# Two small float32 products of a graph network's edge stage, made as float32r products of split operands

## The chip, the cores and the metric

The kernel runs on one core of one Trainium2 chip. The time is device microseconds of one execution; the figure compared is the median of several runs. The profile is one further execution, recorded by the hardware profiler.

## The reference

50000 nodes carry 256 float32 features. 25000 edges, sorted by destination, carry a source, a destination and three attributes. The result is two graph layers one behind the other, each with a residual and a layer norm:

```python
# layer 0: attention over 8 heads, h = x @ W[h]; e = leaky_relu(a_s[src] + a_d[dst]); softmax per destination
# layer 1: graph convolution with edge weights
t = silu(edge_attr @ W1 + b1)          # 3 -> 128
w = sigmoid((t @ W2 + b2)[:, 0])       # 128 -> 1
deg = segment_sum(concat([w, ones]), col)
norm = dinv[row] * ew * dinv[col]
out = segment_sum((h @ Wc)[row] * norm[:, None], col) + bc
```

The change touches only how `t` and `w` are computed: two small products, one with an inner size of 3 and one with an inner size of 128 and a single result, for each of 25088 edges (25000 padded).

## The kernel before

The program is written by hand for each engine: every engine has its own list of instructions and waits on semaphores. It runs in five stages. The first, the edge stage, is the one that the change touches most.

**The edge stage** handles 512 edges and 1024 nodes in a turn, 49 turns in all. `pipeline` (L42) writes the turns out for each engine, the middle ones as a loop; each engine's order of work inside a turn is fixed by the order of its calls. GpSimd gathers the rows of the sources and destinations (L279). VectorE subtracts them (`df`, L438). TensorE transposes the differences (L542) and later the destination rows (L558), ScalarE copies them out of PSUM and VectorE takes the rest, so that a float32 number becomes a pair (`d_hi`, `d_lo`, `x_hi`, `x_lo`) of float32r numbers. Eight float32r products (L574 to L578) then give the attention scores. Interleaved with this run four groups of node tiles, i = 0 to 3: transposes (L519), `xn_hi` on ScalarE (L600), `xn_lo` on VectorE (L443), twelve products (L531 to L533), and the node rows `nrow` on VectorE (L453), which add a bias and empty the two banks that the next group's products write. ScalarE squares the node rows for the norm (L609).

**The edge weights** lie in the same turns. SP loads three rows of 512 attributes into `attr` (L320). TensorE makes the product with `w1_sb` in float32 into bank 2 (L552), ScalarE applies Silu with bias b1 into `hid` (L634), TensorE makes the product with `w2_col` in float32 into row 0 of the same bank (L564), VectorE adds b2 into `pre` (L475), and SP stores it to `edge_pre` (L331).

**The order on each engine in a turn** is: TensorE: transposes of `df`, node transposes 0, node products 3 of the turn before, L552, node transposes 1, node products 0, transposes of the destination rows, node transposes 2, node products 1, L564, node transposes 3, node products 2, the scores. ScalarE: `d_t`, `xn_hi` 0, `d_hi`, the scores `sc` of the turn before, `xn_hi` 1, Silu, two squares of the turn before, `x_hi` (two), `xn_hi` 2, two squares, `xn_hi` 3, four squares. VectorE: `xn_lo` 0, node rows 3 of the turn before, `xn_lo` 1, `d_lo`, node rows 0, `x_lo` (two), `xn_lo` 2, node rows 1, then `df` of the next turn, indices, `pre`, `xn_lo` 3, node rows 2.

**The head of the stage** loads the weights over SP's queue (L288 to L295): indices, attention vectors, W, the gates, `bias_bc`, `dseg`, then the first node rows. ScalarE's queue loads w1, b1, w2, b2 (L586). VectorE waits for these four, for the indices and for constants (L479 to L481) before it copies the first indices, which lets GpSimd gather. In its fourth turn it prepares the weights (L429 to L431).

**The second stage**, a softmax over segments, first loads the four blocks of scores and then `edge_pre` as `wpre` (L735 to L739). VectorE adds the score halves (L852) and runs scans; ScalarE applies the exponential to `wpre` (L796). The third to fifth stages aggregate, normalise and run the convolution; the change does not touch them.

Of the kernel before, what the change touches and what calls it, by code (L numbers as in the profile page):

```python
# [6 lines left out]
FP32 = mybir.dt.float32  # L7
FP32R = mybir.dt.float32r
# [6 lines left out]
P = 128  # L15
# [71 lines left out]
def build(nc, x, edge_index_cols, edge_dst_cols, edge_next_cols, dst_runs, edge_attr_t,  # L87
# [5 lines left out]
    edge_pre = nc.dram_tensor("edge_pre", (1, EP), FP32).ap()  # L93
# [6 lines left out]
    with ctx:  # L100
        def sb(name, shape, dt=FP32, stack=ctx):
            return stack.enter_context(nc.sbuf_tensor(name, shape, dt))
# [3 lines left out]
        def sem(name):  # L106
            used.append(nc.alloc_semaphore(name))
            return used[-1]
# [24 lines left out]
        w1_sb = sb("w1_sb", [3, P])  # L133
        b1_col = sb("b1_col", [P, 1])
        w2_col = sb("w2_col", [P, 1])
        b2_one = sb("b2_one", [1, 1])
# [48 lines left out]
        a_tsb = sem("a_tsb")  # L185
        a_wps = sem("a_wps")
        a_pre = sem("a_pre")
# [12 lines left out]
        with ExitStack() as ph:  # L200
# [3 lines left out]
            att_rows = sb("att_rows", [4 * H, P], stack=ph)  # L204
# [15 lines left out]
            attr = sb("attr", [3, 2, BLK], stack=ph)  # L220
            hid = sb("hid", [P, BLK], stack=ph)
            sc = sb("sc", [4 * H, 2, BLK], stack=ph)
            pre = sb("pre", [1, 2, BLK], stack=ph)
# [4 lines left out]
            squares = sb("squares_a", [P, 2, D], stack=ph)  # L228

            w_t = sb("w_t", [P, H, 4 * P], stack=ph)  # L230
            bias_bc = sb("bias_bc", [P, H * D], stack=ph)
# [7 lines left out]
            for h in range(H):  # L239
                w_loads.append((gate_rows[h * K:(h + 1) * K, :], gate_weights[h:h + 1].partition_broadcast(K)))  # L240
            att_loads = [
                (att_rows[0:2 * H, :], att_src.rearrange("h (c p) -> (h c) p", p=P)),
                (att_rows[2 * H:4 * H, :], att_dst.rearrange("h (c p) -> (h c) p", p=P)),
# [3 lines left out]
                (w2_col[:, :], W2), (b2_one[:, :], b2.rearrange("(p o) -> p o", o=1)),  # L247
# [10 lines left out]
            with nc.Block() as block:  # L258
# [28 lines left out]
                def _(sp):  # L287
                    sp.dma_start(idx_cols[:, :, :], edge_index_cols.rearrange("p (b c) -> p b c", b=EB)).then_inc(s_idx, 16)  # L288
                    for to, of in att_loads:
                        sp.dma_start(to, of).then_inc(s_attload, 16)  # L290
                    for to, of in w_loads:
                        sp.dma_start(to, of).then_inc(s_wmat, 16)
                    sp.dma_start(bias_bc[:, :], bias_gat.rearrange("h d -> (h d)").partition_broadcast(P)).then_inc(s_bload, 16)
# [54 lines left out]
                def _(dve):  # L348
# [107 lines left out]
                    def first(b, s, q):  # L456
# [7 lines left out]
                        node_rows_out(b, s, q, 0)  # L464
                        dve.wait_ge(a_xhi, b + 1)
# [15 lines left out]
                    dve.wait_ge(s_const, 7)  # L481
                    pipeline(dve, EB, SL, SL, [(SL + 1, first), (SL, diff), (0, indices), (SL + 1, second)])
# [3 lines left out]
                def _(pe):  # L486
                    pe.wait_ge(s_const, 5)
                    pe.wait_ge(s_attload, 16 * len(att_loads))
                    nc.tensor.transpose(bank[2][:, 0:4 * H], att_rows[:, :], ident[0:4 * H, 0:4 * H]).then_inc(s_att_ps, 1)
# [20 lines left out]
                    pe.wait_ge(s_mlpload, 16 * len(mlp_loads))  # L510
# [25 lines left out]
                    def turn(b, s, q):  # L536
# [15 lines left out]
                        nc.tensor.matmul(bank[2][:, :], w1_sb[:, :], attr[:, s % 2, :], start=True, stop=True).then_inc(a_zps, 1)  # L552
# [10 lines left out]
                        pe.wait_ge(a_tsb, b + 1)  # L563
                        nc.tensor.matmul(bank[2][0:1, :], w2_col[:, :], hid[:, :], start=True, stop=True).then_inc(a_wps, 1)  # L564
# [19 lines left out]
                def _(act):  # L584
# [33 lines left out]
                    def turn(b, s, q):  # L618
# [56 lines left out]
        s_pre_load = sem("s_pre_load")  # L675
        s_wexp = sem("s_wexp")
# [11 lines left out]
        with s_ph as ph:  # L688
# [7 lines left out]
            wpre = sb("wpre", [P, ET], stack=ph)  # L696
            self_lo = sb("self_lo", [P, C], stack=ph)
# [33 lines left out]
            with nc.Block() as block:  # L731
                @block.sync
                def _(sp):
# [5 lines left out]
                    sp.dma_start(wpre[:, :], edge_pre.rearrange("o (p c) -> (o p) c", p=P)).then_inc(s_pre_load, 16)  # L739
# [50 lines left out]
                def _(act):  # L790
# [4 lines left out]
                    act.wait_ge(s_pre_load, 16)  # L795
# [18 lines left out]
                def _(dve):  # L814
# [34 lines left out]

                    dve.wait_ge(s_score_load, 64)  # L850
# [898 lines left out]
```

## Time and profile before

| | |
|---|---|
| median of 3 runs | 3797.18 us (3782.53 to 3801.77) |
| the profiled execution | 3814.12 us, span from first to last instruction 3812.3 us |
| instructions | 69909 |
| TensorE products busy | 3146.0 us, 83% of the span |
| VectorE busy | 2552.1 us, 67% |
| GpSimd busy | 1915.9 us, 50% |
| ScalarE busy | 1815.2 us, 48% |
| mean granted TensorE clock | 0.907 |

A time without a unit in a row is in microseconds from the start of the span. "Busy" of TensorE has modelled ends: products overlap in the engine's pipeline, so the pace is read from the starts of successive instructions. A float32 product shows as two instructions. In a timeline, equal instructions that follow each other are merged into one row with a count, and brackets give the idle time ahead of a row and what ended it.

### The profile page before, as it was taken

What the parts mean: (1) busy time and instruction counts of PE and PEld (TensorE: products, weight loads), DVE (VectorE), ACT (ScalarE), POOL (GpSimd) and SP (SyncE); (2) the same over time, 40 slices, a digit from 0 to 9 for tenths busy, and PEclk for the clock granted to TensorE, in tenths of its full rate; (3) what the DMA queues carried; (4) which work ended last, traced back from release to release, by engine and by line L of the source; (5) the groups of instructions that cost most, each with busy time, mean ns of one, the idle gap of its engine ahead of it and who ended that gap; (6) DMA issues with size and microseconds to landing.
All of it is one profiled execution on the core that took longest, in us unless ns stands there. A gap on an engine that the chain in (4) does not pass through costs nothing. (4 is left out here: it accounts for less than half of the span.)

```text
span 3812.3 us, 69909 instructions
## 1 busy us (share of the span) xinstructions
PE 3146.0 (83%) x16813; PEld 2494.4 (65%) x16813; DVE 2552.1 (67%) x6488; ACT 1815.2 (48%) x4341; POOL 1915.9 (50%) x1798
## 2 busy tenths in 40 slices
PE   7999999719888888888888884876686555999999
PEld 5777777517776777777677773776675454666665
DVE  5766666575555555555555553999998454888888
ACT  3777777602222222222222221665566454777777
POOL 6555555122444444444444444443444776777775
PEclk8999999859889889988988997999999766999999
DMA  6777777501111111111111112876786797677776
GB/s 210 271 272 273 271 271 272 186 15 40 48 47 53 50 50 50 47 47 47 54 48 50 52 42 81 288 274 240 244 305 240 204 229 204 200 219 217 219 218 197
DMA packets 264737, 604.55 MB, mean 159 GB/s; under 512 B 41097, under 2 KB 136850, under 8 KB 264550
## 3 DMA queue, kind: packets, MB, share of 16 engines
q1 hardware_dynamic: 198526, 464.76, 36.3%
q0 software_dynamic: 65856, 139.12, 13.3%
q8 instruction: 22, 0.36, 0.0%
q14 instruction: 37, 0.30, 0.0%
q10 hardware_dynamic: 296, 0.00, 0.0%
HBM read 409.45 MB, written 237.08 MB: 170 GB/s over the span
## 5 line engine op out<-in xcount | busy, mean ns | idle before, releaser
L1079 DVE SCALAR_TENSOR_TENSOR acc<-bank,beta_cols_sb,acc 128x256 f32<-128x256 f32 x1176 | 506.7, 479 | 688.8 <-PE bank L1140 420.4
L1138 PE MATMUL bank<-w_hi,hi 128*128 128x512 f32 x1568 | 670.5, 428 | 193.6 <-ACT acc L1044 181.4
L1139 PE MATMUL bank<-w_lo,hi 128*128 128x512 f32 x1568 | 657.5, 419 | 0.0
L1140 PE MATMUL bank<-w_hi,lo 128*128 128x512 f32 x1568 | 651.9, 416 | 0.0
L1138 PEld LDWEIGHTS bank<-w_hi,hi 128*128 128x128 f32 x1568 | 323.1, 206 | 282.6 <-ACT acc L1044 200.8
L1044 ACT ACTIVATE acc<-bank,beta_cols_sb 128x256 f32<-128x256 f32 x392 | 163.4, 467 | 670.6 <-PE bank L1140 664.1
L1595 POOL DMA_INDIRECT gin_e<-gcn_tab,lidx_e x392 | 400.2, 1021 | 159.6 <-issue 138.2
L1012 POOL TENSOR_TENSOR grow<-grow,trows 128x1028 f32<-128x1028 f32 x49 | 117.0, 2388 | 709.0 <-DVE grow L1102 650.6
L1616 PE MATMUL bank<-wc,rt_e 128*128 128x256 f32 x1568 | 404.3, 380 | 0.0
L1140 PEld LDWEIGHTS bank<-w_hi,lo 128*128 128x128 f32 x1568 | 322.7, 206 | 73.4
L1139 PEld LDWEIGHTS bank<-w_lo,hi 128*128 128x128 f32 x1568 | 323.7, 206 | 67.9
L1303 PE MATMUL bank<-cwo_hi,rt_hi 128*128 128x256 f32 x784 | 245.2, 313 | 134.7 <-DVE rt_lo L1363 125.7
L1346 ACT ACTIVATE xo<-y,shift,rstd 128x256 f32<-128x256 f32 x392 | 221.7, 591 | 206.4 <-DVE shift L1403 206.4
L279 POOL DMA_INDIRECT xs<-in_x,idx x196 | 198.5, 1013 | 216.4 <-issue 212.9
L1616 PEld LDWEIGHTS bank<-wc,rt_e 128*128 128x128 f32 x1568 | 267.9, 191 | 20.5
L443 DVE TENSOR_TENSOR xn_lo<-bank,xn_hi 128x512 fp32r<-128x512 f32 x196 | 134.0, 684 | 203.3 <-ACT xn_hi L600 203.3
L1303 PEld LDWEIGHTS bank<-cwo_hi,rt_hi 128*128 128x128 f32 x784 | 153.0, 195 | 177.7 <-issue 174.7
L531 PE MATMUL bank<-m_hi,xn_hi 128*128 128x258 f32 x784 | 240.6, 307 | 16.2 <-DVE nrow L453 16.1
L1274 POOL TENSOR_TENSOR xb<-xin,out_bias 128x1024 f32<-128x1024 f32 x98 | 233.5, 2382 | 24.3 <-issue 6.2
L1439 POOL DMA_INDIRECT xr<-x_tab,idx_d x196 | 195.6, 998 | 75.2 <-issue 56.7
L279 POOL DMA_INDIRECT xd<-in_x,idx x196 | 200.2, 1022 | 64.5 <-issue 52.6
L1653 ACT ACTIVATE xo_e<-y_e,shift_e,rstd_e 128x256 f32<-128x256 f32 x392 | 230.3, 590 | 0.5 <-DVE shift_e L1702 0.5
(243 smaller groups left out, 7821.9 us busy)
## 6 DMA issues: line engine op xcount, KB each, us to landing
node_tab<-nrow SPq DMA_DIRECT2D x98, 520.0 KB, 3.8
rin<-node_tab SPq DMA_DIRECT2D x98, 520.0 KB, 4.6
x_tab<-xo SPq DMA_DIRECT2D x98, 520.0 KB, 2.9
xn<-in_x SPq DMA_DIRECT2D x98, 512.0 KB, 3.7
xin<-in_x SPq DMA_DIRECT2D x98, 512.0 KB, 5.2
x1in<-x_tab SPq DMA_DIRECT2D x98, 512.0 KB
out_x<-xo_e SPq DMA_DIRECT2D x98, 512.0 KB, 2.7
gcn_tab<-trow SPq DMA_DIRECT2D x49, 520.0 KB, 5.2
```

The lines of the kernel that those rows point to most:

```text
L279: nc.gpsimd.indirect_dma_start(out=rows[:, s, t, :], out_offset=None, in_=x[:, :], in_offset=bass.IndirectOffsetOnAxis(ap=idx[:, s, c:c + ...
L531: nc.tensor.matmul(to, xn_hi[:, i % 2, k, a, :], m1_hi[:, a, :], start=a == 0, stop=False)
L1079: nc.vector.scalar_tensor_tensor(acc[:, t % 2, h, :], bank[n][:, h * D:(h + 1) * D], beta_cols_sb[:, 2 * n + h, bass.ds(u, 1)], acc[:, t % ...
L1138: nc.tensor.matmul(bank[n][:, :], hi[:, s, a, e], w_hi[:, a, w], start=a == 0, stop=False)
L1139: nc.tensor.matmul(bank[n][:, :], hi[:, s, a, e], w_lo[:, a, w], start=False, stop=False)
L1140: last = nc.tensor.matmul(bank[n][:, :], lo[:, s, a, e], w_hi[:, a, w], start=False, stop=a == A - 1)
L1274: nc.gpsimd.tensor_tensor(xb[:, s, :, :], xin[:, s, :, :], out_bias[:, :].unsqueeze(1).to_broadcast([P, TB, D]), ALU.add).then_inc(c_xb, 1)
L1303: nc.tensor.matmul(to, rt_hi[:, r % RT, a, :], cwo_hi[:, a, :], start=a == 0, stop=False)
L1346: nc.scalar.activation(xo[:, s, t, 0:D], y[:, s, t, :], ACT.Identity, bias=shift[:, s, t:t + 1], scale=rstd2[:, s, t:t + 1]).then_inc(c_fi ...
L1595: nc.gpsimd.indirect_dma_start(out=gin[:, s, t, :], out_offset=None, in_=gcn_tab[:, :], in_offset=bass.IndirectOffsetOnAxis(ap=lidx[:, s, ...
L1616: nc.tensor.matmul(bank[2 + r % 4][:, 0:D], rt[:, r % 4, a, :], wc[:, a, :], start=a == 0, stop=False)
L1653: nc.scalar.activation(xo[:, s, t, :], y[:, s, t, :], ACT.Identity, bias=shift[:, s, t:t + 1], scale=rstd[:, s, t:t + 1]).then_inc(e_fin, 1)
```

## The change

W1 and w2 are split once, at the start, into a float32r part and a float32r rest, on VectorE. All attributes are loaded at once (`attr_all`, in a buffer that a later stage uses), split in the same way, and stored to a table of nine rows in memory: part, rest, part. Against it stand nine rows of W1: part, part, rest. Each turn loads nine rows of 512 instead of three, and one float32r product with nine rows gives what the float32 product gave. Silu's result is split by a copy on ScalarE (`hid_hi`) and a subtraction on VectorE (`hid_lo`); two float32r products with a two-column weight give two rows, which VectorE copies out and SP stores as two rows. The second stage loads both rows and adds them and b2 on VectorE before the exponential. To make room, `att_rows` and `bias_bc` become views of other buffers.

```diff
+                    sp.dma_start(attr_all, edge_attr_t.rearrange("r e -> (r e)").rearrange("(p c) -> p c", p=P)
+                                 ).then_inc(s_attr_in, 16)
                     for to, of in att_loads:
...
+                    hold(sp, s_split, 6, sp_gate)
+                    for part, rows in enumerate((attr_up, attr_rest, attr_up)):
+                        sp.dma_start(attr_parts[3 * part:3 * part + 3, :].rearrange("r e -> (r e)").rearrange("(p c) -> p c", p=P),
+                                     rows[:, :].bitcast(FP32)).then_inc(s_attr_put, 16)
+                    for part, rows in enumerate((w1_up, w1_up, w1_rest)):
+                        sp.dma_start(w1_parts[3 * part:3 * part + 3, :].bitcast(FP32), rows[:, :].bitcast(FP32)
+                                     ).then_inc(s_w1_put, 16)
+                    hold(sp, s_attr_put, 48, sp_gate)
                     hold(sp, s_const, 7, sp_gate)
...
-                        sp.dma_start(attr[:, s % 2, :], edge_attr_t[:, bass.ds(b * BLK, BLK)]).then_inc(a_attr[s % 2], 16)
+                        sp.dma_start(attr[:, s % 2, :].bitcast(FP32), attr_parts[:, bass.ds(b * BLK, BLK)]
+                                     ).then_inc(a_attr[s % 2], 16)
...
                         node_rows_out(b, s, q, 0)
+                        dve.wait_ge(a_hhi, b + 1)
+                        wait_reuse(dve, a_wps, b)
+                        nc.vector.tensor_tensor(hid_lo[:, :], hid[:, :], hid_hi[:, :].bitcast(FP32), ALU.subtract
+                                                ).then_inc(a_hlo, 1)
                         dve.wait_ge(a_xhi, b + 1)
...
-                        nc.vector.tensor_scalar(pre[:, s % 2, :], bank[2][0:1, :], b2_one[0:1, 0:1], None, ALU.add
-                                                ).then_inc(a_pre, 1)
+                        nc.vector.tensor_copy(pre[:, s % 2, :], bank[2][0:2, :]).then_inc(a_pre, 1)
...
+                    dve.wait_ge(s_attr_in, 16)
+                    nc.vector.tensor_copy(attr_up[:, :], attr_all).then_inc(s_split, 1)
+                    nc.vector.tensor_copy(w1_up[:, :], w1_sb[:, :]).then_inc(s_split, 1)
+                    nc.vector.tensor_copy(w2_parts[:, 0:1], w2_col[:, :]).then_inc(s_split, 1)
+                    dve.wait_ge(s_split, 3)
+                    nc.vector.tensor_tensor(attr_rest[:, :], attr_all, attr_up[:, :].bitcast(FP32), ALU.subtract
+                                            ).then_inc(s_split, 1)
...
-                        nc.tensor.matmul(bank[2][:, :], w1_sb[:, :], attr[:, s % 2, :], start=True, stop=True).then_inc(a_zps, 1)
+                        nc.tensor.matmul(bank[2][:, :], w1_parts[:, :], attr[:, s % 2, :], start=True, stop=True).then_inc(a_zps, 1)
...
-                        pe.wait_ge(a_tsb, b + 1)
-                        nc.tensor.matmul(bank[2][0:1, :], w2_col[:, :], hid[:, :], start=True, stop=True).then_inc(a_wps, 1)
+                        pe.wait_ge(a_hhi, b + 1)
+                        pe.wait_ge(a_hlo, b + 1)
+                        nc.tensor.matmul(bank[2][0:2, :], w2_parts[:, :], hid_hi[:, :], start=True, stop=False)
+                        nc.tensor.matmul(bank[2][0:2, :], w2_parts[:, :], hid_lo[:, :], start=False, stop=True).then_inc(a_wps, 1)
...
+                        wait_reuse(act, a_hlo, b)
+                        nc.scalar.activation(hid[:, :], bank[2][:, :], ACT.Silu, bias=b1_col[:, 0:1]).then_inc(a_tsb, 1)
+                        act.wait_ge(a_tsb, b + 1)
                         wait_reuse(act, a_wps, b)
-                        nc.scalar.activation(hid[:, :], bank[2][:, :], ACT.Silu, bias=b1_col[:, 0:1]).then_inc(a_tsb, 1)
+                        nc.scalar.activation(hid_hi[:, :], hid[:, :], ACT.Copy).then_inc(a_hhi, 1)
...
+                    sp.dma_start(wpre_lo[:, :], edge_pre[1:2, :].rearrange("o (p c) -> (o p) c", p=P)).then_inc(s_pre_load, 16)
...
-                    act.wait_ge(s_pre_load, 16)
+                    act.wait_ge(s_pre, 1)
                     nc.scalar.activation(wpre[:, :], wpre[:, :], ACT.Exp, scale=-1.0).then_inc(s_wexp, 1)
...
+                    dve.wait_ge(s_pre_load, 32)
+                    nc.vector.scalar_tensor_tensor(wpre[:, :], wpre_lo[:, :], b2_col[:, 0:1], wpre[:, :], ALU.add, ALU.add
+                                                   ).then_inc(s_pre, 1)
                     dve.wait_ge(s_score_load, 64)
```

## Rows read from the trace of the kernel before

**Rows 1.** Table by stretches: span, busy time (count) per engine, clock, DMA share, GB/s.
```profile
97.00:700.00 603.00, 594.19 (x3995) 460.75 (x3994) 415.16 (x780) 449.02 (x1173) 338.78 (x338) 1.00 0.78 269
```

**Rows 2.** Timeline, first product in turns 3, 4, 49: start, duration, engine, line, operation.
```profile
79.39 2.07 PE L552 MATMUL bank<-attr,w_sb 3*128 3x512 f32 x2
...
96.54 1.12 PE L552 MATMUL bank<-attr,w_sb 3*128 3x512 f32 x2
...
722.00 1.12 PE L552 MATMUL bank<-attr,w_sb 3*128 3x512 f32 x2
```

**Rows 3.** Timeline of one turn, TensorE's products.
```profile
402.31 1.12 PE L552 MATMUL bank<-attr,w_sb 3*128 3x512 f32 x2
...
403.36 0.66 PE L519 MATMUL bank<-ident,xn 128*128 128x128 f32 x4
...
406.98 0.39 PE L531 MATMUL bank<-m_hi,xn_hi 128*128 128x258 f32 x1 [0.20 <-DVE nrow L453]
...
408.62 1.02 PE L564 MATMUL bank<-hid,w_col 128*1 128x512 f32 x2
...
409.57 0.66 PE L519 MATMUL bank<-ident,xn 128*128 128x128 f32 x4
...
409.98 0.37 PE L531 MATMUL bank<-m_hi,xn_hi 128*128 128x258 f32 x1
...
411.50 0.40 PE L574 MATMUL bank<-d_hi,v_diff 128*32 128x512 f32 x1
...
413.35 1.03 PE L542 MATMUL bank<-ident,df 128*128 128x128 f32 x8
```

**Rows 4.** Timeline of the same turn, ScalarE.
```profile
401.98 1.07 ACT L628 ACTIVATE d_hi<-d_t 128x1024 fp32r<-128x1024 f32 x1
...
402.92 0.57 ACT L616 ACTIVATE sc<-bank 32x512 f32<-32x512 f32 x1
...
404.13 0.60 ACT L600 ACTIVATE xn_hi<-bank 128x512 fp32r<-128x512 f32 x1 [0.64 <-PE bank L519]
...
404.62 0.69 ACT L634 ACTIVATE hid<-bank,b_col 128x512 f32<-128x512 f32 x1
...
405.19 0.51 ACT L609 ACTIVATE squares_a<-nrow 128x256 f32<-128x256 f32 x1
...
406.38 1.09 ACT L639 ACTIVATE x_hi<-bank 128x512 fp32r<-128x512 f32 x2
...
414.56 1.09 ACT L623 ACTIVATE d_t<-bank 128x512 f32<-128x512 f32 x2 [0.47 <-PE bank L542]
```

**Rows 5.** Timeline of the same turn, VectorE.
```profile
404.76 0.69 DVE L443 TENSOR_TENSOR xn_lo<-bank,xn_hi 128x512 fp32r<-128x512 f32 x1 [1.27 <-ACT xn_hi L600]
...
405.37 1.22 DVE L462 TENSOR_TENSOR d_lo<-d_t,d_hi 128x1024 fp32r<-128x1024 f32 x1
...
406.50 0.75 DVE L453 TENSOR_TENSOR nrow<-bank,bgat 128x257 f32<-128x257 f32 x2
...
407.49 1.29 DVE L467 TENSOR_TENSOR x_lo<-bank,x_hi 128x512 fp32r<-128x512 f32 x2 [0.24 <-issue]
...
409.30 0.75 DVE L453 TENSOR_TENSOR nrow<-bank,bgat 128x257 f32<-128x257 f32 x2
```

**Rows 6.** Timeline of the head, TensorE's first weight loads of the preparation.
```profile
13.36 6.16 PEld L497 LDWEIGHTS bank<-ident,w_sb 128*128 128x128 f32 x32 [9.30 <-DMA gate_rows<-in_gate_weights]
```

**Rows 7.** Timeline of the second stage, VectorE.
```profile
755.22 2.03 DVE L852 TENSOR_TENSOR s_self<-s_self,self_lo 112x1792 f32<-112x1792 f32 x1 [13.86 <-DMA edge_lo<-scores]
...
777.46 0.36 DVE L861 SCALAR_TENSOR_TENSOR scatter_to<-more,dst_c 128x196 int32<-128x196 f32 x1
```

**Rows 8.** Table by stretches, third stage; columns as in Rows 1.
```profile
1000.00:2200.00 1200.00, 1044.70 (x4435) 850.81 (x4435) 625.85 (x1305) 288.30 (x746) 512.24 (x473) 0.90 0.17 49
1056.00:1064.00 8.00, 6.72 (x17) 5.29 (x18) 3.75 (x9) 2.07 (x7) 6.32 (x7) 0.57 0.24 66
```

**Rows 9.** Timeline of the third stage, TensorE behind a pause.
```profile
1057.28 0.79 PE L1138 MATMUL bank<-w_hi,hi 128*128 128x512 f32 x1 [4.02 <-ACT acc L1044]
```

More of the change, by code:

```diff
@@ L92, in build @@
     scores = nc.dram_tensor("scores", (4 * H, EP), FP32).ap()
-    edge_pre = nc.dram_tensor("edge_pre", (1, EP), FP32).ap()
+    edge_pre = nc.dram_tensor("edge_pre", (2, EP), FP32).ap()
+    attr_parts = nc.dram_tensor("attr_parts", (9, EP), FP32).ap()
     same_row = nc.dram_tensor("same_row", (K, C), BF16).ap()
@@ L133, in build @@
         w1_sb = sb("w1_sb", [3, P])
+        w1_parts = sb("w1_parts", [9, P], FP32R)
+        w2_parts = sb("w2_parts", [P, 2], FP32R)
         b1_col = sb("b1_col", [P, 1])
         w2_col = sb("w2_col", [P, 1])
-        b2_one = sb("b2_one", [1, 1])
+        b2_col = sb("b2_col", [P, 1])
         gate_bc = sb("gate_bc", [P, H])
@@ L185, in build @@
         a_tsb = sem("a_tsb")
+        a_hhi = sem("a_hhi")
+        a_hlo = sem("a_hlo")
         a_wps = sem("a_wps")
+        s_attr_in = sem("s_attr_in")
+        s_split = sem("s_split")
+        s_attr_put = sem("s_attr_put")
+        s_w1_put = sem("s_w1_put")
         a_pre = sem("a_pre")
@@ L219, in build @@
             x_lo = sb("x_lo", [P, A, BLK], FP32R, stack=ph)
-            attr = sb("attr", [3, 2, BLK], stack=ph)
+            attr = sb("attr", [9, 2, BLK], FP32R, stack=ph)
             hid = sb("hid", [P, BLK], stack=ph)
+            hid_hi = sb("hid_hi", [P, BLK], FP32R, stack=ph)
+            hid_lo = sb("hid_lo", [P, BLK], FP32R, stack=ph)
+            attr_all = beta_cols_sb[:, 0:3, :].rearrange("p r c -> p (r c)")
+            attr_up = sb("attr_up", [P, 3 * ET], FP32R, stack=ph)
+            attr_rest = sb("attr_rest", [P, 3 * ET], FP32R, stack=ph)
+            w1_up = sb("w1_up", [3, P], FP32R, stack=ph)
+            w1_rest = sb("w1_rest", [3, P], FP32R, stack=ph)
             sc = sb("sc", [4 * H, 2, BLK], stack=ph)
-            pre = sb("pre", [1, 2, BLK], stack=ph)
+            pre = sb("pre", [2, 2, BLK], stack=ph)
             xn = sb("xn", [P, 4, TB, D], stack=ph)
@@ L228, in build @@
             squares = sb("squares_a", [P, 2, D], stack=ph)
+            att_rows = squares[0:4 * H, 0, 0:P]
             w_t = sb("w_t", [P, H, 4 * P], stack=ph)
-            bias_bc = sb("bias_bc", [P, H * D], stack=ph)
+            bias_bc = d_t[:, :, :, :].rearrange("p s a e -> p (s a e)")
             dseg = sb("dseg", [P, C + 2], I32, stack=ph)
@@ L481, in _ @@
                     dve.wait_ge(s_const, 7)
+                    dve.wait_ge(s_attr_in, 16)
[5 more added lines that the diff above has]
+                                            ).then_inc(s_split, 1)
+                    nc.vector.tensor_tensor(w1_rest[:, :], w1_sb[:, :], w1_up[:, :].bitcast(FP32), ALU.subtract
+                                            ).then_inc(s_split, 1)
+                    nc.vector.tensor_tensor(w2_parts[:, 1:2], w2_col[:, :], w2_parts[:, 0:1].bitcast(FP32), ALU.subtract
+                                            ).then_inc(s_split, 1)
                     pipeline(dve, EB, SL, SL, [(SL + 1, first), (SL, diff), (0, indices), (SL + 1, second)])
@@ L488, in _ @@
                     pe.wait_ge(s_attload, 16 * len(att_loads))
-                    nc.tensor.transpose(bank[2][:, 0:4 * H], att_rows[:, :], ident[0:4 * H, 0:4 * H]).then_inc(s_att_ps, 1)
+                    nc.tensor.transpose(bank[2][:, 0:4 * H], att_rows, ident[0:4 * H, 0:4 * H]).then_inc(s_att_ps, 1)
                     pe.wait_ge(s_wmat, 16 * len(w_loads))
@@ L509, in _ @@
                     last.then_inc(s_v_ps, 1)
-                    pe.wait_ge(s_mlpload, 16 * len(mlp_loads))
+                    pe.wait_ge(s_split, 6)
+                    pe.wait_ge(s_w1_put, 48)
                     def node_transpose(b, s, q, i):
@@ L675, in build @@
         s_pre_load = sem("s_pre_load")
+        s_pre = sem("s_pre")
         s_wexp = sem("s_wexp")
@@ L696, in build @@
             wpre = sb("wpre", [P, ET], stack=ph)
+            wpre_lo = sb("wpre_lo", [P, ET], stack=ph)
             self_lo = sb("self_lo", [P, C], stack=ph)
@@ L738, in _ @@
                     sp.dma_start(edge_lo[0:SP_ROWS, :], scores[3 * H:4 * H, :].rearrange("h (k c) -> (h k) c", k=K)).then_inc(s_score_load, 16)
-                    sp.dma_start(wpre[:, :], edge_pre.rearrange("o (p c) -> (o p) c", p=P)).then_inc(s_pre_load, 16)
+                    sp.dma_start(wpre[:, :], edge_pre[0:1, :].rearrange("o (p c) -> (o p) c", p=P)).then_inc(s_pre_load, 16)
+                    sp.dma_start(wpre_lo[:, :], edge_pre[1:2, :].rearrange("o (p c) -> (o p) c", p=P)).then_inc(s_pre_load, 16)
                     for to, of in w_loads:
```

9 lines of the change are left out of this document (4 added, 5 removed).

## The prediction

> **What bounds the kernel now.** The page's busy shares are a mean over stages of different kinds (TensorE leads with 83%), and the change sits in one of them, so I began with the table by stretches: from 97 to 700 us, in the edge stage, TensorE is busy for 594.19 of 603 us at full clock, VectorE for 415, ScalarE for 449 [rows 1]. The pace of that stage is read from the first small product, which each turn issues once: it starts at 96.54 us in the fourth turn and at 722.00 in the 49th, 45 turns later, so a turn takes 13.90 us [rows 2]. Then I read one turn in the timeline, engine by engine [rows 3 to 5].
>
> Within the turn TensorE almost never rests. Its one wait for another engine that I find stands ahead of L531 at 406.98 (0.20 us, put down to VectorE's node rows [rows 3]). ScalarE waits for TensorE (0.64 us before 404.13), and so does VectorE through ScalarE (1.27 us before 404.76) [rows 4, 5]. So today TensorE sets the pace of a turn. What matters is how much it gives up before something else sets it.
>
> **What TensorE gives up.** The float32 product of the attributes holds it from 402.31 to the next transposes at 403.36: 1.05 us. The one with w2 holds it from 408.62 to 409.57: 0.95 us. What a float32r product of 512 columns costs is in the same turn: eight run from 411.50 to 413.35, so 0.23 us each [rows 3]. The first becomes one such product (with nine rows instead of three, but the eight have 128 rows), the second two. TensorE alone would save 1.05 - 0.23 = 0.82 and 0.95 - 0.46 = 0.49, together 1.31 us of 13.9.
>
> **What the others must do for it.** ScalarE gets hid_hi (128x512, SBUF to SBUF) and must wait for its own Silu. VectorE gets hid_lo (128x512) ahead of x_lo. The copy of pre replaces an addition of the same width from the same bank; I count it at nothing, since what follows it on VectorE serves only the next turn. Neither hid operation stands in the trace. For hid_hi I bound from below by a 512-column copy out of PSUM (0.60 us, and 0.49 until the next instruction starts) and from above by the whole 1024-column copy d_hi, 1.07; I take half of d_hi's 0.94 from start to start, and a little for the fixed part: 0.52 [rows 4]. For hid_lo the subtraction of 1024 columns, d_lo, has 1.13 from start to start [rows 5]; half and a little more is 0.61, and the bounds are 0.5 and 1.13.
>
> **A turn walked through with the change,** in the times of the turn shown.
> ScalarE is the same until sc starts at 402.92. TensorE's next transposes start at 402.59 instead of 403.36 and are done before ScalarE is free, so xn_hi no longer waits: it starts at 402.92 + 0.47 = 403.39 instead of 404.13. Silu follows at 403.88 and ends at 404.57; hid_hi starts at 404.60; the first square starts at 405.12, against 405.19. So the vanished wait (0.74) pays for hid_hi and the wait for Silu (0.67) and little more. The two squares take 0.98 from start to start, and x_hi starts at 406.10 rather than 406.38: it stood 0.2 us waiting for TensorE, and that wait goes too. It ends at 407.19, and x_lo starts at 407.22 instead of 407.49 [rows 4, 5].
> VectorE: xn_lo comes behind xn_hi, at 404.03 instead of 404.76; d_lo at 404.64, the node rows at 405.77, hid_lo from 406.44 to 407.05. hid_hi is done long before, so hid_lo waits for nothing, and it fits into the gap ahead of x_lo with 0.17 us left.
> TensorE: L531 of the second pair comes at 406.25, 0.73 earlier; the w2 products at 407.89; the last transposes at 408.36; and it is ready for the third pair at 408.77. That pair, however, writes the bank which VectorE empties with the node rows of 409.30. These come behind x_lo and xn_lo, so 0.27 earlier only: 409.03, the first half done at 409.45. L531 starts at 409.50 instead of 409.98, 0.48 earlier, and TensorE has stood still for 0.7 us. Before, it had 0.2 us of slack at this place; that and the 0.27 are the whole gain. From there to the next turn nothing changes: eight score products, transposes, d_t.
> So of 1.31 us freed, 0.48 are kept. The turn becomes 13.4 us, and its pace is then set by a ring through three engines: transposes, ScalarE from d_t to x_hi, VectorE from x_lo to the node rows, the third pair, the score products. ScalarE's end of turn is not late either: it now waits 0.47 us for the transposes ahead of the next d_t [rows 4], and what it does last follows the node rows, which come earlier too.
>
> The bounds: hid_hi as long as all of d_hi adds 0.55 to the ring, and a turn is 0.07 longer than now. If the ring did not bind, 1.31 would be kept. In my likeliest case I allow 0.15 to 0.75 a turn.
>
> **Outside the regular turns.** The 45 intervals and the last turn's own half make 46 x 0.48 = 22.1 us. Early on TensorE runs at half clock for a while, and there the first product takes 2.07 us (at 79.39 [rows 2]); the others wait for it there, so I count 1.3 for that turn, 0.8 for the first and 0.4 for the second: 2.5 us.
> Against it stand the loads. The preparation of the weights starts at 13.36 us, released by the last load of SP's weight queue [rows 6]. Ahead of those loads now stands attr_all, 301 KB; the six stores and SP's wait for them come behind the weight loads, ahead only of node loads that TensorE needs some 20 us later. The broadcast of b2 adds 128 tiny packets. I take 1.2 us, from 0.4 (one more issue on SP) to 2. The split on VectorE ahead of the first index copies delays the gathers by some 3 us, but the first difference comes only after the preparation, which hides it.
> In the segment-softmax stage VectorE's chain starts at 755.22, when the last scores land. It now waits first for both rows of edge_pre, queued behind the scores, and then runs one 128x196 operation, 0.36 us by its like [rows 7]. With one more load to land I take 0.8 us, from 0.4 to 2.
> Sum: 22.1 + 2.5 - 1.2 - 0.8 = 22.6 us. The profiled execution took 3814.12 us, 1.82 more than its span; it would take 3791.5. It lies 17 us above the median of the three runs, and I take the same 22.6 off the median: 3797.2 - 22.6 = 3774.6, say 3775.
>
> **Rivals.**
> *TensorE keeps all it frees.* For it: it is 98.5% busy now [rows 1], and the bank may be emptied earlier than I think. Against: ScalarE's and VectorE's work from sc to the node rows is then one row without a gap. 46 x 1.31 + 2.5 - 2.0 = 61 us: 3736.
> *ScalarE's wait for its own Silu eats it.* If from Silu's end to the first square it takes 1.0 us rather than 0.55, x_hi starts 0.2 later than now, TensorE's slack of 0.2 is used up, and a turn gains nothing; the loads, less the early turns, are left: about 3797 to 3799 us. Against: the handovers in this turn are short, from xn_hi's end at 404.73 to xn_lo at 404.76, from x_hi's at 407.47 to x_lo at 407.49 [rows 4, 5].
> *The clock falls (slower).* TensorE would stand still for 0.3, 0.3 and 0.7 us in each turn, where now it stops once and briefly. In the next stage the granted clock is 0.90 in the mean, a fifth of the time at the lower level (1.2 of 2.4 GHz); the stretch from 1056 to 1064 us, at 0.57, is mostly there [rows 8], and in it the products come behind a pause of 4.02 us [rows 9]. A fifth of the edge stage's 690 us would be 138 us, in which TensorE does half its work: 69 us lost, less a tenth of slack, 62: 3775 + 62 = 3837. It decides as soon as pauses of 0.7 us lower the clock; the short one of every turn today does not [rows 1].
> The Trainium skill, TensorE: Matmul & The Clock Gate, section "A second HAM failure mode: psum-queue depth-cycling", speaks for this rival: short stops between groups of products, as a kernel cycles through PSUM banks, made the clock swing there. The trace has a fall behind a long pause and none behind a short one.
>
> **How the numbers follow.** Likeliest case 0.77, all of the gain 0.08, none 0.10, the clock 0.05. About 0.5% (19 us) is what a measurement can tell from no change. My case has its middle at 22 us, so two thirds of it are faster by more: 0.51 + 0.08 = 0.59. Within: 0.26 + 0.08 = 0.34. Slower: the clock and a share of the third, 0.07. The likeliest case's own ends: 0.75 a turn with cheap loads is 3797 - 36 = 3761, 0.15 a turn with dear loads 3792; with some 4 us of scatter between runs, 3757 to 3795, which leaves out the second and the fourth case and most of the third.
>
> **What would show it.** Right: turns of 13.4 us at full clock; ScalarE without its wait ahead of xn_hi; TensorE 0.7 us idle ahead of the third pair, put down to VectorE's node rows; hid_lo ending just before x_hi does. Wrong: turns near 12.6 (all kept) or 13.9 (none), over 0.1 us between Silu's end and hid_hi, a granted clock under 1.0 between 97 and 700 us, or a preparation that starts more than 2 us later than 13.36.

## The result, and the profile after

| | before | after |
|---|---|---|
| median of 4 runs | 3791.97 us (3782.53 to 3801.77) | 3746.03 us (3737.23 to 3756.35) |
| the profiled execution | 3814.12 us | 3748.17 us |

The ratio is 0.988 (95% interval 0.9841 to 0.9918): 46 us faster. Predicted were 3775 us, with 3757 to 3795 as the range. The direction was right; the time fell out of the range, below it.

Each stage's duration, in the two profiled executions, from its first instruction at a fixed line to that of the next stage (of the fifth, to ScalarE's last instruction), shows at once that something else moved as well:

| us | before | after | difference |
|---|---|---|---|
| head, to the first node transposes | 40.4 | 42.0 | +1.6 |
| edge stage | 699.0 | 680.0 | -19.0 |
| second stage | 114.8 | 116.3 | +1.5 |
| third stage | 1515.3 | 1512.2 | -3.1 |
| fourth stage | 581.0 | 534.5 | **-46.5** |
| fifth stage | 858.1 | 857.7 | -0.4 |

The edge stage gave up 19 us. The fourth stage, in which the change edits nothing, gave up 46.5. The two have to be read apart. (The third stage took 1509.7 in kernels below that are before up to its end, so its 3 us mean nothing.)

**The edge stage.** The table by stretches of after, with columns as in [rows 1] (TensorE, weight loads, VectorE, ScalarE, GpSimd, clock, DMA share, GB/s):

```profile
97.00:700.00 603.00, 572.30 (x4053) 473.98 (x4052) 448.61 (x844) 484.84 (x1251) 347.99 (x337) 1.00 0.80 274
```

TensorE no longer fills the stretch (572 of 603 us, against 594 in [rows 1]), and its clock is still granted in full. The timeline of after, TensorE, the product of the attributes in the fourth turn and in the 49th, and one turn between them (the counterpart of [rows 2, 3]; in brackets the idle time ahead and what ended it):

```profile
95.45 0.49 PE L594 MATMUL bank<-attr,w_parts 9*128 9x512 f32 x1
...
390.64 1.03 PE L584 MATMUL bank<-ident,df 128*128 128x128 f32 x8
...
393.50 0.49 PE L594 MATMUL bank<-attr,w_parts 9*128 9x512 f32 x1
393.92 0.66 PE L561 MATMUL bank<-ident,xn 128*128 128x128 f32 x4
...
399.08 0.40 PE L607 MATMUL bank<-hid_hi,w_parts 128*2 128x512 f32 x1
399.32 0.39 PE L608 MATMUL bank<-hid_lo,w_parts 128*2 128x512 f32 x1
399.55 0.60 PE L561 MATMUL bank<-ident,xn 128*128 128x128 f32 x4
400.79 0.39 PE L573 MATMUL bank<-m_hi,xn_hi 128*128 128x258 f32 x1 [0.64 <-DVE nrow L480]
...
404.19 1.04 PE L584 MATMUL bank<-ident,df 128*128 128x128 f32 x8
...
705.10 0.49 PE L594 MATMUL bank<-attr,w_parts 9*128 9x512 f32 x1
```

(705.10 - 95.45) / 45 = 13.55 us a turn, against 13.90. The third pair of products, at 400.79, now waits 0.64 us for VectorE's node rows. The same turn on ScalarE and the start of the next (the counterpart of [rows 4]):

```profile
391.71 1.08 ACT L667 ACTIVATE d_t<-bank 128x512 f32<-128x512 f32 x2 [0.26 <-PE bank L584]
...
394.11 0.57 ACT L660 ACTIVATE sc<-bank 32x512 f32<-32x512 f32 x1
394.69 0.60 ACT L644 ACTIVATE xn_hi<-bank 128x512 fp32r<-128x512 f32 x1
395.18 0.68 ACT L678 ACTIVATE hid<-bank,b_col 128x512 f32<-128x512 f32 x1
395.90 0.63 ACT L681 ACTIVATE hid_hi<-hid 128x512 fp32r<-128x512 f32 x1
396.44 0.49 ACT L653 ACTIVATE squares_a<-nrow 128x256 f32<-128x256 f32 x1
...
397.42 1.06 ACT L686 ACTIVATE x_hi<-bank 128x512 fp32r<-128x512 f32 x2
...
405.40 1.08 ACT L667 ACTIVATE d_t<-bank 128x512 f32<-128x512 f32 x2 [0.41 <-PE bank L584]
```

and on VectorE (the counterpart of [rows 5]):

```profile
397.73 0.68 DVE L494 TENSOR_TENSOR hid_lo<-hid,hid_hi 128x512 fp32r<-128x512 f32 x1
398.51 1.29 DVE L498 TENSOR_TENSOR x_lo<-bank,x_hi 128x512 fp32r<-128x512 f32 x2
399.72 0.68 DVE L470 TENSOR_TENSOR xn_lo<-bank,xn_hi 128x512 fp32r<-128x512 f32 x1
400.31 0.75 DVE L480 TENSOR_TENSOR nrow<-bank,bgat 128x257 f32<-128x257 f32 x2
```

From ScalarE's sc on there is one row of work without a large gap, through x_hi, x_lo and xn_lo to the node rows, and TensorE's third pair hangs on its end. That is the ring of the prediction.

**The fourth stage.** It multiplies, adds the residual and normalises, tile by tile. Two of VectorE's small operations differ between the profiles: a copy of indices, `last_sb`, and `shift`, a product of two columns. Groups by line (count, busy time, mean ns of one), 200 us of the stage, before:

```profile
L1356 DVE COPY last_sb<-rin 128x4 int32 x31 | 59.3, 1911 | 0.0
L1403 DVE SCALAR_TENSOR_TENSOR shift<-mv,rstd 128x4 f32<-128x4 f32 x30 | 3.9, 130 | 0.0
```

and after:

```profile
L1456 DVE SCALAR_TENSOR_TENSOR shift<-mv,rstd 128x4 f32<-128x4 f32 x37 | 24.5, 661 | 0.0
L1409 DVE COPY last_sb<-rin 128x4 int32 x37 | 4.9, 132 | 0.0
```

The copy of 512 indices takes 0.13 us where nothing holds it, and 1.9 us in the mean in this stretch of before; in after it is the shift that is held, for less. Over the whole stage I count what either takes beyond 0.14 us: 91.5 us before, 46.0 after. What is left of the stage is the same: 581.0 - 91.5 = 489.5 and 534.5 - 46.0 = 488.5. That the two add up so has a reason in the table by stretches of this stage, before, with columns as in [rows 1]:

```profile
2400.00:2900.00 500.00, 377.77 (x2756) 338.94 (x2756) 489.51 (x1550) 303.38 (x688) 221.63 (x173) 0.97 0.79 273
```

VectorE is busy for 489.5 of 500 us here, being held included, and for 441.6 of 450 in after: it sets the pace of this stage, so what holds it up lengthens the stage.

### The profile page after: what moved, and what is told of

Read it like the earlier page. It is cut to its first block and busy times, and to the rows that moved or that the text cites. A ratio compares the mean times of both kernels' runs of the same rounds, so it can differ in the third digit from the quotient of the medians.

```text
span 3746.4 us, 70071 instructions
## 1 busy us (share of the span) xinstructions
PE 3088.3 (82%) x16764; PEld 2484.2 (66%) x16764; DVE 2532.2 (68%) x6544; ACT 1841.0 (49%) x4390; POOL 1924.7 (51%) x1798
## 5 line engine op out<-in xcount | busy, mean ns | idle before, releaser
L653 ACT ACTIVATE squares_a<-nrow 128x256 f32<-128x256 f32 x392 | 195.4, 501 | 103.8 <-DVE nrow L480 103.7
```

## The experiments

Three theories stood, with the names that the expectations use: (A) the fourth stage has several paces and falls into one or another by chance or timing, whatever the edge stage does; (B) the fourth stage moved because the change moves addresses, of tables in memory (B1) or of tiles on chip (B2); and, of the edge stage, the ring theory: the ring through three engines, not TensorE, sets the turn, and the second product's split is what closes it.

### Before, unchanged

> The kernel before, unchanged, for a second profile of it. Theory A (the fourth stage, layer norm and projection, takes its time by chance: its pace depends on how GpSimd's long addition meets VectorE's small copies, and that differs from run to run): the fourth stage, 570 us in the first profile, comes out somewhere between 518 and 570 us, and the medians scatter by 20 us. Theory B (it is fixed by where tables or tiles lie in memory): 565 to 575 us again, with the 128x4 copy of indices held up for over 1 us in a like share of the blocks.

Measured: 3762.7 us (10 runs), with the kernel before beside it at 3763.8 (31 runs), ratio 0.9994 (0.9958 to 1.0031). The same program that took 3792 us takes 3763 here. In its profile the turn is 13.89 us and the fourth stage 555.0 instead of 581.0, with 65.5 us of holding: again 489.5 without it. This profile's span is 29.5 us shorter than that of the first one, and 26.0 of them are the fourth stage's. So the fourth stage's time isn't a property of the program alone, and some 28 of the first 46 us are not the change's.

### Before, with the tables in memory where the change puts them

```diff
-    edge_pre = nc.dram_tensor("edge_pre", (1, EP), FP32).ap()
+    edge_pre = nc.dram_tensor("edge_pre", (2, EP), FP32).ap()[0:1, :]
+    attr_parts = nc.dram_tensor("attr_parts", (9, EP), FP32).ap()
...
```

A small store into the new table, with a wait for it, comes with the edit.

> The kernel before with its node tables moved in HBM as in the changed kernel (edge_pre twice as long, and a table of nine rows ahead of them, of which one small store touches a part); no computation differs. Theory B1 (the tables' place in HBM sets when stores land, and so the pace of the fourth stage): fourth stage near 523 us as in the changed kernel, total some 25 to 45 us less than before. Theory A or B2: no difference from before beyond its scatter (3780 to 3802 us).

Measured: 3766.2 us, ratio 1.0008 (0.9966 to 1.0049); fourth stage 534.6 in its one profile, as short as in after; but over ten runs the time is that of before. No lasting effect of the tables.

### Before, with the tiles on chip where the change puts them

```diff
+        w1_parts = sb("w1_parts", [9, P], FP32R)
+        w2_parts = sb("w2_parts", [P, 2], FP32R)
```

> The kernel before with the two new small weight tiles reserved on chip and left unused, so that all tiles behind them lie where the changed kernel has them. Theory B2 (the place of tiles on chip sets the pace of the fourth stage): total some 25 to 45 us less than before, fourth stage near 523 us. Theory A or B1: no difference from before beyond its scatter.

Measured: 3763.3 us, ratio 0.9983 (0.9938 to 1.0028); fourth stage 532.3. Nor of the tiles.

### After, with the two changed tables behind the node tables

```diff
-    edge_pre = nc.dram_tensor("edge_pre", (2, EP), FP32).ap()
-    attr_parts = nc.dram_tensor("attr_parts", (9, EP), FP32).ap()
+    edge_pad = nc.dram_tensor("edge_pad", (1, EP), FP32).ap()
...
+    edge_pre = nc.dram_tensor("edge_pre", (2, EP), FP32).ap()
+    attr_parts = nc.dram_tensor("attr_parts", (9, EP), FP32).ap()
...
```

> The changed kernel with edge_pre and the table of nine rows declared behind the node tables, so that these lie where they lay before. The edge stage has to keep its 13.55 us a turn under every theory. Theory B1: the fourth stage goes back to about 570 us, and the total to 3770 to 3780 us. Theory A or B2: 3737 to 3756 us as measured for the changed kernel.

Measured: 3751.5 us, ratio 0.9962 (0.9921 to 1.0003), turn 13.55, fourth stage 528.5 (39.4 held, 489.1 left). Theory B falls with these three: wherever the addresses lie, the stage is 489 us and what is held.

### The first product's split alone

After, with the product of w2 left in float32: no hid_hi, no hid_lo, one row of edge_pre.

```diff
-                        pe.wait_ge(a_hhi, b + 1)
-                        pe.wait_ge(a_hlo, b + 1)
-                        nc.tensor.matmul(bank[2][0:2, :], w2_parts[:, :], hid_hi[:, :], start=True, stop=False)
-                        nc.tensor.matmul(bank[2][0:2, :], w2_parts[:, :], hid_lo[:, :], start=False, stop=True).then_inc(a_wps, 1)
+                        pe.wait_ge(a_tsb, b + 1)
+                        nc.tensor.matmul(bank[2][0:1, :], w2_col[:, :], hid[:, :], start=True, stop=True).then_inc(a_wps, 1)
```

> The changed kernel with the product with w2 left in float32 (no hid_hi, no hid_lo, one row of edge_pre, b2 added as before). The ring theory (a turn is set by transposes, ScalarE from d_t to x_hi, VectorE from x_lo to the node rows, the third pair, the scores): without hid_hi, x_hi starts as soon as the transposes of the destination rows are done, 0.26 us earlier than in the changed kernel; the third pair then waits hardly at all: a turn of 13.30 us, less than the 13.55 of the whole change. The rival (TensorE's own work sets the turn): 13.9 - 0.82 = 13.1 at best, and in any case the whole change, which takes 0.49 us more off TensorE, would have to be the shorter one.

Measured: the turn is 13.30 us, as expected, so half the change gives more than the whole. The two runs took 3727.1 and 3794.5 us, too few and too far apart for a ratio; the turn is the result here. TensorE shows no wait in the turn read, and the 0.60 us that the turn falls by are nearly all of what the cheaper product frees (1.05 - 0.42 = 0.63).

### The second product's split alone

After, with the product of the attributes left in float32 over three rows:

```diff
-                        nc.tensor.matmul(bank[2][:, :], w1_parts[:, :], attr[:, s % 2, :], start=True, stop=True).then_inc(a_zps, 1)
+                        nc.tensor.matmul(bank[2][:, :], w1_sb[:, :], attr[:, s % 2, :], start=True, stop=True).then_inc(a_zps, 1)
```

> The changed kernel with the product of the attributes left in float32, three rows, loaded as before (no table of nine rows, no split at the start but that of w2). Ring theory: xn_hi waits for TensorE as before, and hid_hi comes on top of it, so x_hi is 0.47 us later than in the kernel before, 0.2 of which TensorE's slack takes up: a turn of 14.15 us, slower than the 13.90 before, although TensorE has less to do. Rival (TensorE's work): 13.90 - 0.49 = 13.41 us.

Measured: the turn is 14.15 us, 0.25 longer than before, as expected; 3775.8 us, ratio 1.0012 (0.9979 to 1.0045). Its timeline, ScalarE:

```profile
395.73 0.60 ACT L619 ACTIVATE xn_hi<-bank 128x512 fp32r<-128x512 f32 x1 [0.48 <-PE bank L536]
396.23 0.69 ACT L653 ACTIVATE hid<-bank,b_col 128x512 f32<-128x512 f32 x1
396.94 0.63 ACT L656 ACTIVATE hid_hi<-hid 128x512 fp32r<-128x512 f32 x1
```

and TensorE:

```profile
401.83 0.39 PE L548 MATMUL bank<-m_hi,xn_hi 128*128 128x258 f32 x1 [0.65 <-DVE nrow L462]
```

ScalarE still waits for TensorE ahead of xn_hi, since the dear first product stands in front; hid_hi then has no vanished wait to pay for it, and all that follows is late. TensorE frees 0.49 us and stands still for 0.65.

### Two squares taken off the ring

After, with the two squares that ScalarE makes between hid_hi and x_hi moved behind the next xn_hi:

```diff
                         nc.scalar.activation(hid_hi[:, :], hid[:, :], ACT.Copy).then_inc(a_hhi, 1)
-                        if not (isinstance(b, int) and b == 0):
-                            square(b - 1, (s - 1) % SL, 3)
...
+                        if not (isinstance(b, int) and b == 0):
+                            square(b - 1, (s - 1) % SL, 3)
```

> The changed kernel with ScalarE's two squares of the turn before moved behind x_hi and the xn_hi that follows it. Ring theory: x_hi starts 0.26 us earlier (then held by the transposes of the destination rows), but x_lo comes behind hid_lo and so 0.15 us earlier only: a turn of 13.40 us. If the ring runs elsewhere: 13.55 us as in the changed kernel.

Measured: turn 13.36 us against 13.40 expected; 3733.5 us (2 runs), ratio 0.9881 (0.9791 to 0.9971), fourth stage 534.2. The same work in another order gains 0.19 a turn; a turn that TensorE's work set would not have moved. In its timeline ScalarE waits 0.49 us for TensorE ahead of x_hi, and what is next on the ring is VectorE, where hid_lo ends only as x_lo starts:

```profile
393.53 0.68 DVE L494 TENSOR_TENSOR hid_lo<-hid,hid_hi 128x512 fp32r<-128x512 f32 x1
394.13 1.28 DVE L498 TENSOR_TENSOR x_lo<-bank,x_hi 128x512 fp32r<-128x512 f32 x2
```

### Before, with the fourth stage's copy on GpSimd

```diff
+                        nc.gpsimd.tensor_copy(last_sb[:, bass.ds(b, 1), :],
+                                              rin[:, s, :, LAST:LAST + 1].rearrange("p t o -> p o t").bitcast(I32)
+                                              ).then_inc(c_ids, 1)
...
-                    pipeline(dve, NT, U, U, [(0, indices), (2, res_low), (OUT_LAG + 1, add_residual),
+                    pipeline(dve, NT, U, U, [(2, res_low), (OUT_LAG + 1, add_residual),
```

> The kernel before with one operation of the fourth stage moved: the copy of four index columns a block (128x4 int32) goes from VectorE to GpSimd, which makes the long additions. In six profiles so far the fourth stage lasted 489 us (within 1) plus what two small VectorE operations, this copy and the shift, took beyond 0.14 us each. Theory A (VectorE's small operations on two on-chip streams stand still while GpSimd's 2.4 us addition runs, and the phase is chance): the copy costs nothing any more, only the shift's share is left, 23 to 45 us in the profiles: fourth stage 489 to 535 us, the total 10 to 40 us less than before and less scatter upwards. Rival (the copy's time is something else, such as a late load that it waits for): the time reappears at the next operation that needs the same rows, and the stage stays at 528 to 581 us.

Measured: 3756.3 us, ratio 0.9964 (0.9932 to 0.9995); fourth stage 535.4. That is the upper end of what theory A allows (489 to 535) and lies in the rival's range too (528 to 581), so the length alone decides nothing. The copy is never held now, but the shift is, for 53.8 us. Groups by line, 300 us of the stage:

```profile
L1406 DVE SCALAR_TENSOR_TENSOR shift<-mv,rstd 128x4 f32<-128x4 f32 x56 | 45.9, 820 | 0.0
```

One victim gone, the other takes its place: the cause is not the copy. Nor is it a late load, as the rival had it: the shift reads `mv` and `rstd`, none of the loaded rows, and each of the 64 shifts over 0.3 us started while GpSimd's addition ran and ended 0.02 to 0.03 us after it.

### After, unchanged

> The changed kernel, unchanged, beside more runs of the kernel before. If the 46 us of the first measurement held 16 to 18 us of the change (19 us in the edge stage, given back in part by the loads at the head and by the second stage) and otherwise a fourth stage that happened to be slow in the runs of before, the ratio is 0.9955 (0.993 to 0.998). If the change itself quickens the fourth stage as well, it is 0.988 again.

Measured: 3745.2 us (11 runs) beside 3768.7 of the kernel before (20 runs), ratio 0.9934 (0.9893 to 0.9976); turn 13.54, fourth stage 535.5 (48.7 held). The gain is about half of what the first runs showed.

### Before, with neither operation to be held

In addition to the copy on GpSimd, the shift as four operations of one column, so that its second factor comes as a scalar and not as a second tensor:

```diff
-                            nc.vector.scalar_tensor_tensor(shift[:, s, :], mv2[:, s, :, 0], -1.0, rstd2[:, s, :],
-                                                           ALU.mult, ALU.mult).then_inc(c_shift, 1)
+                            for t in range(TB):
+                                last = nc.vector.tensor_scalar(shift[:, s, t:t + 1], mv2[:, s, t, 0:1], rstd2[:, s, t:t + 1], -1.0,
+                                                               ALU.mult, ALU.mult)
+                            last.then_inc(c_shift, 1)
```

> The kernel before with both small operations of the fourth stage changed: the copy of indices on GpSimd, and the shift made by four one-column operations with a per-partition factor, which read only one stream each. Theory A (two on-chip streams meet GpSimd's addition): no operation is held up any more; the stage lasts 482 us plus some 0.2 us a block for the three more operations, 500 to 510 us, and the total is 20 to 45 us less than before, with hardly any scatter upwards. Rival 1 (whatever VectorE runs at that moment is held up, or the loads set the pace, 300 GB/s): 528 to 540 us again.

Measured: 3746.3 us (10 runs, 3741.7 to 3748.5), ratio 0.9909 (0.9873 to 0.9945); fourth stage 520.8, over the 500 to 510 expected and under the 528 to 540 of the rival. Nothing is held (all 392 pieces take 0.18 to 0.21 us, 323 of them started while an addition ran), but four pieces cost more than one operation did. Groups by line:

```profile
L1407 DVE TENSOR_SCALAR shift<-mv,rstd 128x1 f32<-128x1 f32 x232 | 31.6, 198 | 0.0
```

The 232 pieces, 58 blocks of four, keep VectorE busy for 31.6 us, 0.54 a block. In the run before, 535.4 - 53.8 = 481.6 us of the stage were left with 0.14 a block for the shift; 481.6 + 98 x (0.54 - 0.14) is 521, so the miss is the price of the pieces. The ten runs lie within 7 us of each other, where before, beside them, ran from 3755 to 3816: the spread of the program was this stage's.

### After, with the same two edits

> The changed kernel with the fourth stage freed as before it was for the kernel before, so that the two differ by this change alone and neither has the held-up operations. The kernel before with that fourth stage took 3746.3 us, ten runs within 7 us. If the change is worth what the traces of its stages show (19 us in the edge stage and its head together, 1.6 us of it given back in the second stage), this one takes 3728 to 3731 us, again with little scatter. If the change does something to the later stages too, it is outside 3722 to 3737 us.

Measured: 3730.1 us (8 runs, 3725.5 to 3735.3), ratio to before 0.9912 (0.9878 to 0.9946), fourth stage 521.1, as long as the 520.8 of the kernel above. With that stage quiet on both sides the change alone is worth 3746.3 - 3730.1 = **16.2 us**. The two were measured on different occasions; the shortest runs of before beside them, 3755.2 and 3752.6, put some 3 us of doubt on it. The profiles agree within that: the edge stage is 696.2 and 680.1 us, the second stage 113.7 and 115.8, the spans 3741.7 and 3728.7.

### The first product's split and the quiet fourth stage

The edit of the first product's split alone and the same two edits of the fourth stage.

> The first product alone in float32r (turn of 13.30 us) and the fourth stage as in the run beside it. If both theories hold, the gains add: 27 us from the edge stage, less 1 us at the head, and 20 to 45 us from the fourth stage: 3690 to 3720 us, a ratio of 0.980 to 0.988, less than the changed kernel.

Measured: 3714.0 us (6 runs, 3709.8 to 3718.8), ratio 0.9817 (0.9768 to 0.9866), turn 13.31, fourth stage 520.6: the fastest kernel of all, 32 us below after. Against before with the same fourth stage, measured together with it, it is 3746.3 - 3714.0 = 32.3 us, of which the turns make 46 x 0.59 = 27. Against after with that stage it is 3730.1 - 3714.0 = 16.1 us, of which the turns make 46 x 0.24 = 11, with the same 3 us of doubt. So this half of the change is worth some 32 us, and the other half takes some 16 of them back.

## Why the prediction was right in direction and wrong in size

**The step that failed first: "It lies 17 us above the median of the three runs, and I take the same 22.6 off the median".** This takes the rest of the program to last as long after as in the three runs shown. The profile held a reason not to: a profiled execution 17 us above the median of the same program, and in a stage that the change doesn't touch a 0.13 us copy that takes 1.9. The fourth stage had no part in my working. The four runs of before all lay 19 to 38 us above the later 3764; after's did not. The runs themselves have no profile; that their excess lay in the fourth stage is read from the one profiled execution, and from the quiet kernels' scatter of 7 to 10 us. In place of a stage that stays as it was the runs showed one of no fixed length: 581.0, 555.0 and 534.5 us in the profiles of before, before again and after, and 521 with nothing held. What the change gives once that is taken out is 16.2 us, and 3792 - 16 = 3776 would have been the time had the fourth stage stayed as it was. The direction was forecast for a reason that held; that the measured gain stood so clear of the scatter was luck in those four runs.

**The regular turns: right mechanism, 0.35 instead of 0.48 us.** Point by point, from the start of the `df` transposes: xn_hi was expected at 3.94 and came at 4.05; Silu 4.43 and 4.54; hid_hi 5.15 and 5.26; the first square 5.67 and 5.80; x_hi 6.65 and 6.78; x_lo 7.77 and 7.87; the third node rows 9.58 and 9.67; the third pair 10.05 and 10.15; the next turn 13.42 and 13.55. The whole loss is there at xn_hi and is carried along; every step behind it has the predicted length within 0.03 us. Two terms were mis-sized, each of them for one turn of two:
- "the eight run from 411.50 to 413.35, so 0.23 us each", taken as the price of the nine-row product. It holds TensorE for 393.92 - 393.50 = 0.42 us. The weight load of that product isn't done ahead; it starts with the product, as the timeline of after, weight loads, shows:
```profile
393.49 0.18 PEld L594 LDWEIGHTS bank<-attr,w_parts 9*128 9x128 f32 x1
...
398.96 0.08 PEld L607 LDWEIGHTS bank<-hid_hi,w_parts 128*2 128x2 f32 x1
```
  0.18 + 0.23 is 0.41, which fits; no run takes that load away. The two of w2 go at 0.24 and 0.23, as expected; the weight load of the first, at 398.96, lies ahead of its product at 399.08. So TensorE frees 0.63 + 0.48 = 1.11 us, not 1.31, and in this turn xn_hi is held up by its transposes again: it starts 0.58 us behind sc (394.69 - 394.11), where 0.47 is sc's own time.
- d_t starts 1.07 us behind the first `df` transposes in one turn and 1.21 in the next (391.71 - 390.64 and 405.40 - 404.19 above). Before has both as well: 414.56 - 413.35 = 1.21 stands in [rows 3, 4], but I walked the turn in which it is 1.07. In the later turn sc and xn_hi are late by this, and there xn_hi starts 0.48 us behind sc: the transposes don't hold it up.

**The early turns: 2.5 expected.** First product to fourth, the profiles show 55.1 us before and 52.5 after, 2.6 less. But the two kernels that are before with an edit in the fourth stage alone needed 52.4. The term isn't shown to be the change's.

**Head and second stage: -1.2 and -0.8 expected.** The preparation starts at 14.83 instead of 13.36 [rows 6], and the first node transposes are 1.6 us later (0.6 in the two profiles with the quiet fourth stage):

```profile
14.83 5.20 PEld L538 LDWEIGHTS bank<-ident,w_sb 128*128 128x128 f32 x25 [9.30 <-DMA gate_rows<-in_gate_weights]
```

The second stage grew by 1.5 to 2.1, about twice the term or more; VectorE's new operation, 0.42 us long, stands in front of the chain, released by the load of the second row, the counterpart of [rows 7]:

```profile
738.61 0.42 DVE L901 SCALAR_TENSOR_TENSOR wpre<-wpre_lo,b_col,wpre 128x196 f32<-128x196 f32 x1 [14.62 <-DMA wpre_lo<-edge_pre]
738.95 2.02 DVE L905 TENSOR_TENSOR s_self<-s_self,self_lo 112x1792 f32<-112x1792 f32 x1
```

So 46 x 0.35 = 16.1, less 1.6 and 1.5 to 2.1 for the loads, and 0 to 2.6 from the early turns: 12 to 16 us, beside the 16.2 measured and the 22.6 of the prediction.

**The rivals.** *TensorE keeps all it frees* falls: 13.55, not 12.6, with 0.64 us idle ahead of the third pair (0.7 predicted, and put down to VectorE's node rows, as predicted). It is right of the first product alone (13.30). *ScalarE's wait for its own Silu* falls: Silu ends at 395.86 and hid_hi starts at 395.90. *The clock falls* falls too: 1.00 between 97 and 700 us, as in [rows 1]. The section of the Trainium skill that was named for it (TensorE: Matmul & The Clock Gate, "A second HAM failure mode: psum-queue depth-cycling") tells of short stops between groups of products with which the clock swung; here one of 0.64 us in each turn leaves it at the upper level. Of the stops of 0.3, 0.3 and 0.7 us that this rival reckoned with, the turn read has the last alone.

**What I overlooked: the two halves of the change.** The walk charged hid_hi to the vanished wait, which the first product frees, and so showed both facts, but I summed them as one edit. The first alone gains 0.60 a turn, the second alone loses 0.25, and together they gain 0.35.

## What to carry to other kernels

Walk a change's parts one at a time: one that frees the busiest engine can still close a ring through others, and here leaving it out was worth some 16 us. Before taking a gain off a median, look for what makes runs of the same program differ, first of all for a short instruction whose mean is ten times its shortest. See where a product's weight load starts: the one that starts with its product here seems to add its length to it.

## What the runs showed of the hardware

**A small VectorE operation can be held until an operation of GpSimd ends.** Timeline of the fourth stage, before, GpSimd and VectorE:

```profile
2603.27 2.37 POOL L1274 TENSOR_TENSOR xb<-xin,out_bias 128x1024 f32<-128x1024 f32 x1
...
2603.59 2.07 DVE L1356 COPY last_sb<-rin 128x4 int32 x1
```

and after:

```profile
2608.53 2.38 POOL L1327 TENSOR_TENSOR xb<-xin,out_bias 128x1024 f32<-128x1024 f32 x1
...
2609.99 0.93 DVE L1456 SCALAR_TENSOR_TENSOR shift<-mv,rstd 128x4 f32<-128x4 f32 x1
```

2603.59 + 2.07 = 2605.66 and 2603.27 + 2.37 = 2605.64; 2610.92 and 2610.91. It is so throughout: of the 41 copies and 29 shifts that took over 0.3 us in the profile of before, every one started while such an addition ran and ended 0.02 to 0.03 us after it; of the copies and shifts that started while none ran, none took over 0.17 us. The reciprocals beside them, with one tensor in and of the same 128x4, took 0.18 us at most, and the shift in one-column pieces, with its second factor as a scalar, is not held either.

The Trainium skill, SBUF — State Buffer, section "Who interferes with whom", has the rule: VectorE shares a pair of ports to that memory with GpSimd; a VectorE instruction with two inputs there and a GpSimd instruction that reads there exclude each other, as do a VectorE copy in a mode that uses both ports and a GpSimd instruction, and whichever comes second waits for the first to finish. The 70 held operations, where VectorE came second, agree with it; which mode the copy ran in no row shows.

**The stage therefore runs at several paces.** Before its next round GpSimd waits for a store of `x_tab` to land (86 waits, 261 us together, between 2400 and 2900 us of before); where its addition then falls among VectorE's operations decides whether the copy or the shift is caught. Over the ten profiles with both operations in place the held time lies between 39 and 92 us, and the stage less the held time at 487 to 490. Why the four first runs of before, one behind the other, all were long ones, stays open. So does whether the change makes such phases rarer. The later runs give no sign of it: after ran over 3760 us in 3 of 11, before over 3780 in 9 of the 20 beside them, but in 26 of all 92 (one of 9532 us left out).

**Also open:** why ScalarE's d_t starts 0.14 us later in every other turn, in every kernel profiled.
